# Down products of one expert dealt out between the gate-up products of the next

**Profiler page.** One profiled execution on the slowest core, in us unless ns is written; L12 is line 12 of the kernel. 1 busy time (PEld: TensorE's weight loads), 2 busy tenths in 40 slices (PEclk: granted clock), 3 DMA queues, 4 the chain that ended last, 5 costly groups with the idle time before them and its releaser, 6 DMA issues.

```text
span 1177.7 us, 25355 instructions
## 1 busy us (share of the span) xinstructions
PE 1121.8 (95%) x7109; PEld 985.0 (84%) x7110; DVE 870.9 (74%) x1945; ACT 738.6 (63%) x1507; POOL 496.0 (42%) x457
## 2 busy tenths in 40 slices
PE   3999979999999899999999999999999999999992
PEld 3788865899999888888898888888898988888881
DVE  7787753774333588888888888888888888888861
ACT  3222243223222488888888888888888888888861
POOL 4445310017777234444343534444443534444423
PEclk8999989999999999999999999999999999999996
DMA  4553251114444388887888888888888888888838
GB/s 176 149 187 126 97 185 53 55 55 135 135 144 129 120 263 268 254 265 250 254 265 248 267 247 269 253 264 259 256 260 252 269 245 275 251 269 257 259 50 143
DMA packets 70558, 240.14 MB, mean 204 GB/s; under 512 B 13407, under 2 KB 15583, under 8 KB 61630
## 3 DMA queue, kind: packets, MB, share of 16 engines
q1 hardware_dynamic: 38494, 169.73, 43.1%
q0 software_dynamic: 32032, 70.01, 23.9%
HBM read 193.39 MB, written 48.46 MB: 205 GB/s over the span
## 4 chain that ended last, share of the span: by engine, by line
PE 89%; DVE 4%; DMA 2%; POOL 1%; issue 1%; ACT 1%; SPq 0%; POOLq 0%; DVEq 0%; ACTq 0%
PE PS L1565 25%; PE PS L1582 23%; PE PS L1567 12%; PE PS L1305 6%; PE PS L1307 6%; PE PS L1306 6%; PE PS L1453 4%; PE PS L1508 4%; PE PS L1411 1%; DMA rows<-x_rows 1%; PE PS L1335 1%; PE PS L1362 1%; PE PS L1403 1%; POOL out L581 1%; PE PS L1459 1%
## 5 line engine op out<-in xcount | busy, mean ns | idle before, releaser
L1565 PE MATMUL PS<-xT,parts 128*128 128x384 f32 (+1 forms) x1536 | 433.4, 353 | 0.0
L1567 PE MATMUL PS<-xT,parts 128*128 128x192 f32 (+1 forms) x1536 | 386.7, 252 | 0.0
L563 POOL DMA_INDIRECT out<-ot,tokc x128 | 186.2, 1455 | 382.6 <-ACT ot L748 348.9
L1211 DVE TENSOR_TENSOR parts<-raw,parts 128x704 fp32r<-128x704 f32 (+2 forms) x448 | 336.9, 797 | 2.1 <-ACT parts L687 0.3
L687 ACT ACTIVATE parts<-raw 128x704 fp32r<-128x704 f32 (+2 forms) x448 | 299.7, 710 | 4.6 <-PE PS L1459 4.6
L1565 PEld LDWEIGHTS PS<-xT,parts 128*128 128x128 f32 (+1 forms) x1536 | 275.1, 179 | 11.3
L1582 PE MATMUL PS<-parts,actC 128*96 128x512 f32 (+1 forms) x1152 | 280.9, 397 | 0.0
L1567 PEld LDWEIGHTS PS<-xT,parts 128*128 128x128 f32 (+1 forms) x1536 | 278.5, 181 | 2.8
L1582 PEld LDWEIGHTS PS<-parts,actC 128*96 128x96 f32 (+1 forms) x1152 | 181.2, 162 | 72.0 <-DVE actC L1253 0.7
L548 POOL DMA_INDIRECT xg<-token_rows,gtok x128 | 135.3, 1057 | 60.2 <-issue 38.4
L536 POOL DMA_INDIRECT slot_token<-tok_id,slot_of x96 | 94.1, 981 | 127.1 <-DVE slot_of L1125 98.1
(11 more groups left out here) (213 smaller groups left out, 1473.5 us busy)
## 6 DMA issues: line engine op xcount, KB each, us to landing
raw<-wgu SPq DMA_DIRECT2D x64, 1408.0 KB
raw<-wdA SPq DMA_DIRECT2D x64, 512.0 KB, 6.6
raw<-wdB SPq DMA_DIRECT2D x64, 192.0 KB, 7.8
xrow<-x_rows SPq DMA_DIRECT2D x8, 1024.0 KB, 6.4
token_rows<-rows SPq DMA_DIRECT2D x4, 1152.0 KB, 12.5
raw<-ctxT SPq DMA_DIRECT2D x4, 1024.0 KB, 10.0
out<-xrow SPq DMA_DIRECT2D x8, 512.0 KB, 2.9
out<-fb POOLq DMA_DIRECT2D x8, 512.0 KB, 12.4
```

The lines of the kernel that those rows point to most:

```text
L563: pool.indirect_dma_start(out, bass.IndirectOffsetOnAxis(ap=tokc[:, par, c:c + 1], axis=0), ot[:, par, c, :], None, bounds_check=T - 1, oo ...
L1211: v.tensor_tensor(w_part(par, 1, lo, n, r), raw[0:r, par * WE + lo:par * WE + lo + n], w_part(par, 0, lo, n, r).bitcast(F32), ALU.subtract ...
L1565: mm(PS[0:r, b0 + u, 0:2 * CAP], w_part(par, 0, lo, r), xT[:, par, k, :, :].rearrange("p t n -> p (t n)"), start=(k == 0), stop=False)
L1567: last = mm(PS[0:r, b0 + u, 0:CAP], w_part(par, 1, lo, r), xT[:, par, k, 0, :], start=False, stop=(k == KH - 1))
```

**Timings so far.**

| | before |
|---|---|
| median of 3 runs | 1178.56 us |
| profiled execution, its own time | 1179.44 us |
| its span | 1177.7 us |
| busy TensorE / VectorE / ScalarE / GpSimd | 1121.8 / 870.9 / 738.6 / 496.0 us |
| chain that ended last, share of TensorE | 89% |
| xlC copy, mean (192 of them) | 487 ns |
| guC sum, mean (192 of them) | 553 ns |
| silu of the experts, mean | 364 ns |
| product of silu and up, mean | 367 ns |
| rounding of the product, mean | 360 ns |

**Computes.**

```python
x = x + tanh(g_xattn) * xattn(layernorm(x), token_ids, ctx)        # four dense experts by token id
x = x + tanh(g_ffn) * ffn(layernorm(x))
# ffn, with T = 2048 tokens of H = 512, E = 64 experts, M = 352, 192 slots each:
scores = softmax(x @ gate_weight.T)                                # best 3 groups of 8, then best 6 experts
buf = zeros(E * 192, H).at[slot].set(x[tok]).reshape(E, 192, H)    # slot = expert * 192 + min(rank, 191)
g = einsum('ech,emh->ecm', buf, Wg)
u = einsum('ech,emh->ecm', buf, Wu)
out = einsum('ecm,ehm->ech', silu(g) * u, Wd).reshape(E * 192, H)
y = sum(out[slot].reshape(T, 6, H) * topk_w, axis=1)
result = y + (silu(x @ Sg.T) * (x @ Su.T)) @ Sd.T                  # the last term is the shared expert
```

**Modification.**

- The 18 down products of expert e-1 no longer stand together behind its gate-up products: one stands behind each pair of the first two blocks of expert e, and one more behind each of these two blocks.
- The last block (96 rows) no longer uses pairs of 384 and 192 columns, but three products of 192 columns each. Its gate and up are then whole in their PSUM banks, and silu and product read them there: one xlC copy and one guC sum per expert go.
- Gate-up and down weights have semaphores and loads of their own. ScalarE and VectorE have a new order within a step: the end of expert e-1, gate-up weights of e+1, first block of e, x of e+1, down weights of e, second block of e.
- The slot weights of e+1 are read in step e, a step sooner, and the gathers are issued a step sooner; gtok, wcol and tokc have four buffers instead of two.

The core of the diff (cut; the removed order of ScalarE and VectorE is in the listing above):

```diff
-            def gather_rows(e, par):
+            def gather_rows(e, four):
+                par = four % 2
 
                 pool.wait_ge(s_gt, e + 1)
                 if not isinstance(e, int) or e > 1:
@@ -546,7 +551,7 @@
                     if c == 0 and (not isinstance(e, int) or e > 1):
                         wait_apart(pool, s_tx, e - 1)
...
                     pool.indirect_dma_start(xg[:, par, c, :], None, token_rows,
-                                            bass.IndirectOffsetOnAxis(ap=gtok[:, par, c:c + 1], axis=0),
+                                            bass.IndirectOffsetOnAxis(ap=gtok[:, four, c:c + 1], axis=0),
                                             bounds_check=T - 1, oob_is_err=False).then_inc(s_xg[par], 16)
...
-                gather_rows(e + 2, e)
-                add_rows(e, e)
-            with pool.Fori(0, E // 2 - 2) as it:
-                for p in range(2):
-                    gather_rows(2 * it + 4 + p, p)
-                    add_rows(2 * it + 2 + p, p)
-            add_rows(E - 2, 0)
-            add_rows(E - 1, 1)
+            gather_rows(2, 2)
+            gather_rows(3, 3)
+            with pool.Fori(0, E // 4 - 1) as it:
+                for four in range(4):
+                    gather_rows(4 * it + 4 + four, four)
+                    add_rows(4 * it + four, four)
...
+            def keep_x_lo(e, par, m):
+
+                act.wait_ge(s_cgu, 3 * e + m + 1)
+                if not isinstance(e, int) or e > 0:
+                    act.wait_ge(s_cg, 2 * e + m - 1)
+                nc.scalar.activation(xlC[:, m, :, :], PS[:, cbank(par, m), CAP:2 * CAP], ACT.Copy).then_inc(s_cxlc, 1)
+
+            def silu(e, par, m):
+                if m < 2:
+                    act.wait_ge(s_cg, 2 * e + m + 1)
+                    gate = guC[:, m, 0, :]
+                else:
+                    act.wait_ge(s_cgu, 3 * e + 3)
+                    gate = PS[0:MT[2], cbank(par, 2).start, 0:CAP]
+                if not isinstance(e, int) or e > 0:
+                    act.wait_ge(s_cac, 3 * e + m - 2)
+                nc.scalar.activation(suC[0:MT[m], m, :], gate, ACT.Silu).then_inc(s_csu, 1)
+
+            def hi_act(e, par, m):
+                act.wait_ge(s_cac, 3 * e + m + 1)
+                if not isinstance(e, int) or e > 1:
+                    act.wait_ge(s_cd, 2 * (e - 1))
+                nc.scalar.activation(actC[0:MT[m], par, 0, m, :], acC[0:MT[m], m, :], ACT.Copy).then_inc(s_ahi, 1)
+
+            def scaled(e, four, c):
+                par = four % 2
+                if c == 0:
+                    act.wait_ge(s_wc, 2 * (e + 1))
+                    if not isinstance(e, int) or e > 1:
+                        act.wait_ge(s_add, 32 * (e - 1))
+                        act.wait_ge(s_last[par], (e - par) * 8)
+                act.wait_ge(s_cd, 2 * e + c + 1)
+                nc.scalar.activation(ot[:, par, c, :], PS[0:HC, 4 + c, :], ACT.Copy,
+                                     scale=wcol[:, four, c:c + 1]).then_inc(s_ot, 1)
+
+            def stepC(e, four, back, more):
+                par = four % 2
+                if back:
+                    silu(e - 1, 1 - par, 2)
                 if more:
+                    hi_gu(e + 1, 1 - par, 0)
+                if back:
+                    hi_act(e - 1, 1 - par, 2)
                 if more:
+                    for k in range(1, KH):
+                        hi_gu(e + 1, 1 - par, k)
+                keep_x_lo(e, par, 0)
                 if more:
                     hi_x(e + 1, 1 - par, 0)
                     hi_x(e + 1, 1 - par, 1)
+                silu(e, par, 0)
+                hi_d(e, par, 0)
+                hi_act(e, par, 0)
+                hi_d(e, par, 1)
+                hi_d(e, par, 2)
+                keep_x_lo(e, par, 1)
+                if back:
+                    scaled(e - 1, (four + 3) % 4, 0)
+                silu(e, par, 1)
+                if back:
+                    scaled(e - 1, (four + 3) % 4, 1)
+                hi_act(e, par, 1)
...
+            def weights_of(e, par, four, more2):
                 dve.wait_ge(s_xg[par], (e - par) * 16 + 32)
+                if not isinstance(e, int) or e > 3:
+                    dve.wait_ge(s_ot, 2 * (e - 3))
+                    dve.wait_ge(s_add, 32 * (e - 3))
+                v.tensor_scalar(wcol[:, four, :], xg[:, par, :, bass.ds(e + H, 1)].rearrange("p c o -> p (c o)"),
                                 tg[0:HC, 1:2], None, ALU.mult).then_inc(s_wc, 1)
+                v.tensor_tensor(tokc[:, four, :], list_T[:, bass.ds(e, 1), :].rearrange("p e c -> p (e c)"),
                                 last_skip[:, :], ALU.add).then_inc(s_wc, 1)
                 if more2:
+                    row_index(e + 2, (four + 2) % 4)
+
+            def gu_sum(e, par, m):
+
+                dve.wait_ge(s_cxlc, 2 * e + m + 1)
+                if not isinstance(e, int) or e > 0:
+                    dve.wait_ge(s_cac, 3 * e + m - 2)
+                v.tensor_tensor(guC[:, m, :, :], PS[:, cbank(par, m), 0:CAP], xlC[:, m, :, :], ALU.add).then_inc(s_cg, 1)
+
+            def gated(e, par, m):
+                dve.wait_ge(s_csu, 3 * e + m + 1)
+                if not isinstance(e, int) or e > 0:
+                    dve.wait_ge(s_ahi, 3 * e + m - 2)
+                up = guC[:, m, 1, :] if m < 2 else PS[0:MT[2], cbank(par, 2).start + 1, 0:CAP]
+                v.tensor_tensor(acC[0:MT[m], m, :], up, suC[0:MT[m], m, :], ALU.mult).then_inc(s_cac, 1)
+
+            def lo_act(e, par, m):
+                dve.wait_ge(s_ahi, 3 * e + m + 1)
+                v.tensor_tensor(actC[0:MT[m], par, 1, m, :], acC[0:MT[m], m, :],
+                                actC[0:MT[m], par, 0, m, :].bitcast(F32), ALU.subtract).then_inc(s_alo, 1)
+
+            def stepC(e, four, back, more, more2=True):
+                par = four % 2
+                if back:
+                    gated(e - 1, 1 - par, 2)
                 if more:
+                    lo_gu(e + 1, 1 - par, 0)
+                if back:
+                    lo_act(e - 1, 1 - par, 2)
                 if more:
+                    for k in range(1, KH):
+                        lo_gu(e + 1, 1 - par, k)
+                gu_sum(e, par, 0)
                 if more:
                     lo_x(e + 1, 1 - par, 0)
+                    lo_x(e + 1, 1 - par, 1)
+                gated(e, par, 0)
                 if more:
+                    weights_of(e + 1, 1 - par, (four + 1) % 4, more2)
+                lo_d(e, par, 0)
+                lo_act(e, par, 0)
+                lo_d(e, par, 1)
+                lo_d(e, par, 2)
+                gu_sum(e, par, 1)
+                gated(e, par, 1)
+                lo_act(e, par, 1)
+
             for k in range(KH):
...
+            def down_product(e, par, n):
+
+                m, c, t = n // 6, n // 3 % 2, n % 3
+                pa, pb = ((0, 0), (0, 1), (1, 0))[t]
+                r = MT[m]
+                if n == 0:
+                    pe.wait_ge(s_wdl, 3 * (e + 1))
+                    if not isinstance(e, int) or e > 0:
+                        pe.wait_ge(s_ot, 2 * e)
+                    else:
+                        pe.wait_ge(s_res, NTOK)
+                if n % 6 == 0:
+                    pe.wait_ge(s_alo, 3 * e + m + 1)
+                ins = mm(PS[0:HC, 4 + c, :], actC[0:r, par, pa, m, c * HC:(c + 1) * HC],
+                         w_part(par, pb, WGU + m * H, H, r), start=(m == 0 and t == 0), stop=(m == 2 and t == 2))
+                if m == 2 and t == 2:
+                    ins.then_inc(s_cd, 1)
+
+            def gate_up_whole(e, par, m, back):
+
+                b0 = cbank(par, m).start
+                if not isinstance(e, int) or e > 0:
+                    if m == 0:
+                        pe.wait_ge(s_cg, 2 * e)
+                    else:
+                        pe.wait_ge(s_cac, 3 * e)
+                for u in range(2):
+                    for k in range(KH):
+                        if m == 0 and u == 0:
+                            pe.wait_ge(s_wgl, KH * e + k + 1)
+                        lo = k * 2 * M + u * M + m * P
+                        mm(PS[:, b0 + u, 0:2 * CAP], w_part(par, 0, lo, P),
+                           xT[:, par, k, :, :].rearrange("p t n -> p (t n)"), start=(k == 0), stop=False)
+                        last = mm(PS[:, b0 + u, 0:CAP], w_part(par, 1, lo, P), xT[:, par, k, 0, :],
+                                  start=False, stop=(k == KH - 1))
+                        if u == 1 and k == KH - 1:
+                            last.then_inc(s_cgu, 1)
+                        if back:
+                            down_product(e - 1, 1 - par, 9 * m + 4 * u + k)
+                if back:
+                    down_product(e - 1, 1 - par, 9 * m + 8)
+
+            def gate_up_rest(e, par):
+
+                b0 = cbank(par, 2).start
+                pe.wait_ge(s_cg, 2 * e + 1)
+                for u in range(2):
+                    for k in range(KH):
```

(215 more changed lines are left out.)

42 lines of the change are left out of this document (5 added, 37 removed).

**After the run.** Faster: a run takes 0.72% less time than it did.

The changed kernel takes 1170.77 us (median of four runs, 1169.51 to 1172.51); beside them the kernel before took 1179.73 us. The ratio is 0.9928, with a 95% interval of 0.9904 to 0.9951: about 9 us faster, where 21.6 were forecast, and inside the range of 1146 to 1178. The profiled execution took 1170.79 us, with a span of 1168.2 us; before it was 1177.7 us, so the two traces differ by 9.5 us.

What follows compares the result with a forecast made beforehand. The prediction took TensorE to bound the expert stage. From 1178.6 us it took 26 us for covered weight loads and added 4.5 us for the last block and the end, giving 1157 us, range 1146 to 1178.

Steps and rivals of the forecast that it cites:

- wide pairs moving behind a down product: Expert stage: wide pairs following a 512-column down product take 0.26 us instead of 0.29; gain 26 us over 64 experts.
- the last block: Last 96 inner rows of each expert: 24 matmuls of 192 columns replace 8 pairs; free if loads are covered, 3 us allowed.
- the end: Behind the last expert: silu, product, rounding and remainder stand ahead of 18 bare down products, costing about 1.5 us.
- the alternation: Follow-up's rival, expert stage: alternating PSUM banks or matmul lengths itself gains; step stays 11.28 us, time about 1171; no chance given.
- the smaller work of ScalarE and VectorE: Follow-up's rival, expert stage: their shorter, reordered work gains; step stays 11.28 us, time about 1171 us; no chance given.
- the count and the price of the gain per expert: Per expert: 15 more of 16 wide pairs follow a down product, at 0.027 us each, making 0.4 us.
- gathers were off the path and stay there: Gathers, with slot weights, were not on the critical path and would not come onto it; no cost was put on them.
- The way to a slower kernel: Expert stage: 24 short matmuls show 10 ns load each (15 us), second-scaled-copy waits add 16 us; about 1183 us; slower: 0.13.

**Why the forecast had the direction right and the size wrong.**

The forecast said that TensorE alone sets the pace of the expert stage, that the gain must come from wide pairs moving behind a down product, and that this is worth 26 us, less 4.5 us for the last block and the end. The direction and this mechanism held, the size did not: the kernel became about 9 us faster (1179.73 to 1170.77 us), not 21.6.

**The main cause of the gain** is where the load of 128 weight columns stands. Behind a 192-column matmul a wide pair (384 columns, then 192) takes 0.29 us; behind a 512-column down product it takes 0.26 us, as pairs with 96 weight columns do also behind a 192-column matmul. With everything else of the change kept but the down products in rows of nine, the kernel took 1191.19 us, 20.4 us more than with them dealt out, and its step 11.60 us instead of 11.28. With as many dealt out, but inside the pair, so that the wide load again stands behind a 192-column matmul, it took 1197.2 us; its 384-column matmuls took 0.20 us again and not 0.17 to 0.18, and the 6 us above the kernel with rows of nine match one late down product per step (0.33 instead of 0.23 us on the mean). So it is this neighbourhood, and neither the alternation nor the smaller work of ScalarE and VectorE.

The Trainium skill, page "TensorE: Matmul & The Clock Gate", section "LDWEIGHTS (loading the stationary operand)", puts a weight load at its columns divided by 1.2, in ns, whatever the rows; its section "Back-to-back issue gap" puts the gap of an isolated matmul of N moving columns at the full clock at N / 2.4 + 2.5 ns. By these, an estimate, 128 columns take 107 ns and 192 moving columns cover 82 of them: 24 ns would show, and with 96 weight columns (80 ns) nothing. The trace agrees: 0.29 against 0.26 us. By the same formula a 512-column matmul takes 216 ns; here a down product takes 232 to 233 ns, and the measurement decides. The records of the loads themselves are longer than these figures, 0.19 us for 128 columns and 0.16 us for 96, but lie the same 0.03 us apart. The transposes load 128 columns each too and follow one another every 0.08 us, sooner than 107 ns; there too the measurement decides.

**The step that failed is the count and the price of the gain per expert.** The forecast let 15 more of the 16 wide pairs of an expert follow a down product, 15 x 0.027 = 0.40 us. Measured were 0.28 us for the two wide blocks and the down products together (8.75 to 8.47 us).

- Two pairs in each step are not covered: the first of the first block stands behind the narrow last block, and the first of the second block behind the transposes. Before, one of 16 pairs was covered; now 14 are. That makes 13 more, not 15, and 13 x 0.026 = 0.34 us. Moving one down product between the transposes and the second block covers one more: the step went from 11.28 to 11.26 us.
- The other 0.06 us are small: the down products take 0.233 instead of 0.232 us each, and the later pairs of the second block 0.265 instead of 0.262. Why is open.

Forecast were 64 x 0.40 = 26 us, and 61 steps of 0.28 us make 17: this is 9 of the 12.6 us that were missed.

**What the forecast did not have at all is the start.** It said that gathers were off the path and stay there. TensorE now idles 3.9 us between 410 and 430 us. The first step has no down products, so TensorE stands 1.64 us at the second step until VectorE has summed the second block of the first. And the gather for expert 2 takes 9.17 us (before 5.4 to 7.2) beside two gate-up loads issued 3 us apart and a load of down weights, and it is needed sooner, as the transposes now stand behind a step's first block (418.4 instead of 422.3 us); it is waited for 2.25 us. With the second gate-up load, and the down weights behind it, held back until the gather had landed, this wait vanished, and in this one run the span went from 1168.2 to 1166.0 us.

**The last block** was allowed 3 us. It takes 2.15 instead of 2.12 us, 2 us over the kernel: eight more matmuls cost next to nothing, as each of the 24 takes the 0.09 us that a 192-column matmul takes in a pair.

**The end** was put at 1.5 us, for a chain of silu, product, rounding and remainder ahead of the last 18 down products. That chain is hidden: these products start with the first block's part, which is ready, and run without a wait (18 in 4.16 us). But the second last expert's rows are added later than before, and the last addition waits for them: 1.7 us. That the size comes out near is luck.

**The way to a slower kernel** that the forecast named was 10 ns of load on each of the 24 short matmuls (15 us) and 0.25 us per expert of waiting for the second scaled copy (16 us); by its own terms this makes about 1185 us, not 1183. It did not come about: the last block takes 0.03 us more per expert in all, and in the step at 700 us the second scaled copy ends 0.5 us ahead of the first down product (709.57 and 710.05 us). This copy is close, though.

**The rest of the change costs time by itself.** With the down products in rows it is 11.9 us slower than the kernel before (1191.19 against 1179.29 us). Some 4.5 us are 62 steps of 0.07 us (one more uncovered pair, the last block, slower down products), and 3.7 us the two idle times at the start; the remainder was not taken apart.

**What to carry to other kernels.**

Where TensorE is full, look at which matmul each weight load hides behind. Here a load of 128 columns showed behind a matmul of 192 columns and not behind one of 512, and dealing the long products out between the short ones gained 0.026 us for each load that became covered. Count the loads by their new neighbours one by one, with those at the seams. And price the first turn of a re-staged loop from the rows by itself: there one engine has less to do than in the steady state, and loads are issued together that are apart later.

**What was not expected of the hardware.**

The eight transposes hand a lag of about 0.06 us, counted from start to start, to what follows them. A pair behind them takes 0.35 us instead of 0.26, of which 0.03 is its own uncovered load; a down product put there takes 0.29 us instead of 0.23.

With two loads of 1408 KB, the down weights and the gathers in flight, the DMA engines moved 355 GB/s at a share of 1.01 (410 to 420 us), where the steady stage moves 264 GB/s at 0.93. The gather that mattered landed 9.17 us after its issue instead of 5.4 to 7.2; with the second large load and the down weights held back it landed within some 5 us.
